# Strassen's seven products for the keys-times-tokens product of tiles 3 to 8

## The chip, the cores and the metric

The kernel runs on the 8 NeuronCores of one Trainium2 chip. Each core computes one of the eight sequences of the batch (4096 tokens of 1024 features) by itself; no data passes between cores. The metric is the device time in microseconds (us) of the slowest core. Engines are called by the profile's names: PE (TensorE), PEld (its weight loads), DVE (VectorE), ACT (ScalarE), POOL (GpSimd), SP (SyncE, which only issues transfers here).

## The reference, cut to what matters

```python
x = x + attn(layernorm(x)); x = x + ffn(layernorm(x))
# attn, xn = layernorm(x), 16 heads of 64, per sequence:
k = relu(xn @ Wk + bk); v = xn @ Wv + bv; q = relu(xn @ Wq + bq); u = xn @ Wu + bu
kv = einsum('nd,ne->de', k, v)          # per head, over all 4096 tokens
kv = clip(abs(kv), .01, 100) * sign(kv)
out = (u * layernorm(q @ kv)) @ Wo + bo
```

Since v is linear in xn, the kernel never forms v. It forms G = xn^T k, a 1024 x 1024 matrix summed over the 4096 tokens, and then kv = G^T Wv per head, plus the sum of the keys times bv. G is the product that the change is about.

## The kernel before, in words

A core works on 8 tiles of 512 tokens (tile t = 0 to 7; the "tiles 3 to 8" of the change are t = 2 to 7). Each engine runs its own list of instructions, written by hand, and semaphores join them (`p_g` counts what PE has finished of G, `v_g` what DVE has evicted of it, `a_k` finished keys, `a_ln` normalised pieces, `p_k` and `v_k` key halves on PE and DVE).

**Key phase.** Per 128 tokens (a "chunk") PE computes two halves of the keys (L391, `key_chunk`), each half in one of banks 2 to 5; DVE adds the bias on the way out to `keys` (L1043, `evict_half`), ACT applies relu (L732), POOL adds the chunk to the running key sum `ks` (L1549). In between DVE and ACT normalise chunks of the tile two ahead (L986, L1020, L723) into `ln_tm`, and SP turns each of them by a transposing transfer (L1441) into `ln1[t % 2]`, where PE reads it about five chunks later. ACT issues the load of x for tile 6 and for tile 7 (`xa`, 2 MB each) at the fourth chunk of tiles 4 and 5's normalising.

**G in two parts.** After tile 1, `gram(0, i)` for i = 0 to 7 sums tiles 0 and 1 for 128 features each; ACT copies it to float32 tiles `gp[i]`. After tile 7, `gram(1, i)` (L416) does tiles 2 to 7: for each i, 24 chunks times two halves of the key columns, 48 matmuls that fill two banks; DVE adds `gp[i]` and writes bfloat16 `gt[i]` (L1053, `evict_g`), while PE goes on with i + 1 in two other banks. `kv_part(i)` (L430) multiplies `gt[i]` by `wv_sb`; these stand between the later `gram(1, i)`.

**Around it.** SP, after the last transposes: the whole-tile transposes of tiles 0 and 1 for the query phase (L1446, L1449), then six stores of normalised tiles 2 to 7 to HBM (L1451, needed again later), then, once all of G is done, the loads of `bo_b`, `xr[0]` and `xr[1]`. POOL, after the last key sum: the loads of `wv` (L1554), `wq` (L1560), `wu` (L1562), each after the one before has landed, and `wo` (L1565) after the last product of kv. PE then starts the query projections (L348) with `wq_sb`. After that come attention's eight tiles and the feed-forward part, in which PE is again nearly always busy.

Of the kernel before, what the change touches and what calls it, by code (L numbers as in the profile page):

```python
# [42 lines left out]
PARTS = ("m3", "m1", "m4", "m5", "m2", "m6", "m7")  # L43

# [28 lines left out]
def build_nc():  # L73
# [65 lines left out]
    ln_tm = [at("ln_tm%d" % i, 4096, BF16, W2O + (24 + 8 * i) * KB) for i in range(6)]  # L139
# [5 lines left out]
    gt = [at("gt%d" % i, 1024, BF16, o) for i, o in enumerate([E2O + 2 * KB] + gpo[:7])]  # L145
# [157 lines left out]
    v_init = sem("v_init")  # L303
# [28 lines left out]
    def pe(e):  # L332
# [66 lines left out]
        def gram(part, i):  # L399

            n = 8 * part + i
            if n < 2:
                e.wait_ge(a_tr, 16)
            elif n < 10:
                e.wait_ge(a_g, 2 * n - 2)
            else:
                e.wait_ge(v_g, 2 * i - 2)
            tiles = range(2, 8) if part else range(2)
            if part and i == 0:
                e.wait_ge(a_ln, 24)  # L410
            for t in tiles:
                for u in range(4):
                    if i == 0:
                        e.wait_ge(a_k, 4 * t + u + 1)
                    for hf in (0, 1):
# [160 lines left out]
        for i in range(8):  # L576
            gram(0, i)
# [13 lines left out]
        for j in range(8):  # L591
            if j == 2:
                kv_part(7)
                kv_bias()
                e.wait_ge(v_g, 14)
# [387 lines left out]
    def dve(e):  # L983
# [751 lines left out]
```

## Time and profile before

| | us |
|---|---|
| median of 3 runs (lowest to highest) | 1436.47 (1433.93 to 1460.18) |
| the profiled execution, its own time | 1436.95 |
| its span on the slowest core (core 1) | 1435.4 |
| spans of the 8 cores | 1422.5 to 1435.4 |
| PE busy / DVE busy / ACT busy / POOL busy | 1405.7 / 1000.5 / 571.1 / 275.9 |
| G of tiles 2 to 7 with its kv parts, on PE | 166.3 to 257.1 |

A busy share says which engine has most work over the whole span, not what a stage waits for; for the stage of the change the engines are read side by side in the timeline. Matmul records last longer than the pace at which they follow each other (379 ns against 216 ns), so a matmul's price is taken from a run of many of them.

### The profile page before, as it was taken

To read this page: it belongs to the slowest core of one execution; us is meant where nothing else is said; L and a number is where in the kernel's file an instruction comes from. 1 tells how busy PE (TensorE), PEld (TensorE's weight loads), DVE (VectorE), ACT (ScalarE), POOL (GpSimd) and SP (SyncE) were. 2 spreads that over 40 slices of the span, in tenths; PEclk is the share of its full clock that TensorE was granted. 3 is DMA by queue.
4 is the path that set the end of the run, shared out by engine and by line. 5 is a ranking of instruction groups with operands and counts; after the bars stand their busy time and mean duration, and the time that the engine had idled before them with its cause. 6 is when DMAs were issued, how large, how long until landed. Compare 5 with 4: busy or idle time off the path is not lost.

```text
span 1435.4 us, 23741 instructions; the slowest of 8 cores (1422.5 to 1435.4 us)
## 1 busy us (share of the span) xinstructions
PE 1405.7 (98%) x7966; PEld 773.6 (54%) x7966; DVE 1000.5 (70%) x1539; ACT 571.1 (40%) x1029; POOL 275.9 (19%) x226
## 2 busy tenths in 40 slices
PE   7999999999999999999999999899999999999998
PEld 4444444444444444444444477377485584784863
DVE  5757311276687776866964988688797787887885
ACT  3667300445654454534013046055073171470640
POOL 0535500243455334500110000000000001000000
PEclk9999999999999999999999999999999999999999
DMA  8668695726984455478887671853925819619344
GB/s 256 208 170 190 113 213 115 191 45 191 191 228 141 118 167 154 119 168 164 148 265 264 185 230 60 234 206 118 278 105 152 293 56 247 252 54 297 150 147 176
DMA packets 140293, 253.26 MB, mean 176 GB/s; under 512 B 95376, under 2 KB 95376, under 8 KB 125584
## 3 DMA queue, kind: packets, MB, share of 16 engines
q1 hardware_dynamic: 125952, 184.63, 43.4%
q0 software_dynamic: 12112, 58.73, 17.6%
q10 hardware_dynamic: 2112, 8.39, 1.9%
q8 instruction: 68, 1.11, 0.3%
q14 instruction: 49, 0.40, 0.1%
HBM read 190.91 MB, written 62.91 MB: 177 GB/s over the span
## 4 chain that ended last, share of the span: by engine, by line
PE 82%; DMA 9%; DVE 3%; issue 2%; ACT 1%; POOL 1%; SPq 1%; DVEq 0%; ACTq 0%; POOLq 0%
PE psum L548 20%; PE psum L655 17%; PE psum L348 14%; PE psum L416 8%; PE psum L633 6%; PE psum L391 5%; PE psum L480 4%; PE psum L497 4%; DMA w<-w1t 3%; DMA w<-w2p_d 2%; DMA w<-w2t 1%; DMA bk_b<-cst_bc 1%; PE psum L457 1%; PE psum L448 1%; DMA x_sb<-x_d 1%
## 5 line engine op out<-in xcount | busy, mean ns | idle before, releaser
L548 PE MATMUL psum<-w,hs 128*128 128x512 bf16 x1120 | 244.0, 379 | 6.6 <-DMA w<-w2p_d 4.1
L964 ACT ACTIVATE h_sb<-x_sb,cf 128x256 bf16<-128x256 f32 x384 | 173.6, 501 | 60.7 <-DVE x_sb L1372 23.1
L953 ACT COPY x_sb<-psum 128x512 f32<-128x512 f32 x144 | 78.5, 574 | 292.8 <-PE psum L655 292.8
L548 PEld LDWEIGHTS psum<-w,hs 128*128 128x128 bf16 x1120 | 109.1, 98 | 140.4 <-issue 9.8
L1292 DVE TENSOR_TENSOR hs<-h_sb 128x2048 bf16<-128x2048 bf16 x70 | 84.2, 1219 | 59.5 <-PE psum L548 41.6
L348 PE MATMUL psum<-ln,wu_sb 128*128 128x512 bf16 x512 | 118.7, 379 | 1.0 <-DVE prod L1150 1.0
L480 PE MATMUL psum<-l3c,w 128*128 128x512 bf16 x512 | 111.2, 379 | 3.0 <-DVE w L1184 3.0
L633 PE MATMUL psum<-wo_sb,prod 128*128 128x512 bf16 x512 | 114.1, 379 | 0.0
L348 PE MATMUL psum<-ln,wq_sb 128*128 128x512 bf16 x512 | 113.1, 379 | 0.0
L416 PE MATMUL psum<-keys,ln_tm 128*128 128x512 bf16 x512 | 111.5, 379 | 0.0
L1306 DVE TENSOR_TENSOR x_sb<-psum,x_sb 128x512 f32<-128x512 f32 x140 | 90.2, 683 | 29.1 <-PE psum L548 26.6
L655 PE MATMUL psum<-xs,w 128*128 128x256 bf16 x768 | 99.5, 273 | 0.0
L391 PE MATMUL psum<-wk_sb,ln 128*128 128x512 bf16 x448 | 97.8, 379 | 1.3 <-DMA ln<-ln_tm 1.1
L548 PE MATMUL psum<-w,h_sb 128*128 128x512 bf16 x448 | 97.8, 379 | 0.0
L884 ACT ACTIVATE h_sb<-psum,cf 128x512 bf16<-128x512 f32 x64 | 43.8, 687 | 133.5 <-PE psum L480 133.3
L655 PE MATMUL psum<-l3c,w 128*128 128x256 bf16 x768 | 91.7, 273 | 0.0
L655 PE MATMUL psum<-l3c,tr 128*128 128x256 bf16 x768 | 91.7, 273 | 0.0
L1646 POOL DMA_DIRECT2D out<-x_sb x31 | 22.2, 717 | 359.4 <-DVE x_sb L1306 284.4
L1150 DVE SCALAR_TENSOR_TENSOR prod<-psum,cf,z 128x512 bf16<-128x512 f32 x64 | 47.8, 749 | 57.5 <-PE psum L348 55.8
L805 ACT ACTIVATE q_sb<-psum,cf 128x512 bf16<-128x512 f32 x64 | 43.4, 682 | 103.9 <-PE psum L348 103.4
L480 PEld LDWEIGHTS psum<-l3c,w 128*128 128x128 bf16 x512 | 50.1, 98 | 63.6 <-issue 3.5
L348 PEld LDWEIGHTS psum<-ln,wu_sb 128*128 128x128 bf16 x512 | 49.9, 98 | 61.6 <-issue 1.5
(132 smaller groups left out, 2098.2 us busy)
## 6 DMA issues: line engine op xcount, KB each, us to landing
w<-w2p_d SPq DMA_DIRECT2D x78, 1024.0 KB, 9.3
x_sb<-x_d POOLq DMA_DIRECT2D x32, 512.0 KB, 7.6
out<-x_sb POOLq DMA_DIRECT2D x31, 512.0 KB, 8.0
ln_d<-ln_tm SPq DMA_DIRECT2D x8, 1024.0 KB, 35.1
xa<-x ACTq DMA_DIRECT2D x4, 2048.0 KB, 10.2
xr<-x SPq DMA_DIRECT2D x4, 2048.0 KB, 12.2
x_sb<-x SPq DMA_DIRECT2D x4, 2048.0 KB, 15.1
w<-w1t POOLq DMA_DIRECT2D x8, 1024.0 KB, 11.5
```

Source lines behind the costliest of these rows:

```text
L348: mm = e.matmul(out, w[:, k * D + j * 128:k * D + (j + 1) * 128], ch(src, k), start=(k == 0), stop=(k == 7), skip_group_check=True)
L391: mm = e.matmul(bank(2 + (n + hf) % 4), ln1[t % 2][:, k * T + u * 128:k * T + (u + 1) * 128], wk_sb[:, k * D + hf * 512:k * D + (hf + 1) * ...
L416: mm = e.matmul(bank((0 if i % 2 else 6) + hf), ln_tm[slot(t)][:, u * D + i * 128:u * D + (i + 1) * 128], k_tm[slot(t)][:, u * D + hf * 51 ...
L480: mm = e.matmul(b, chunk1(jc // 4, jc % 4, k), ch(l3c, k), start=(k == 0), stop=(k == 7), skip_group_check=True)
L497: mm = e.matmul(bank(2 * u + nh), h_sb[:, jc * T + u * 128:jc * T + (u + 1) * 128], w2_sb[s][:, kk * 512:(kk + 1) * 512], start=(n < 2 and ...
L548: mm = e.matmul(bank(2 * (i % 2) + 1 - v), a, unit(t, pos)[:, kk * 512:(kk + 1) * 512], start=(kc == 0), stop=(kc == 15), skip_group_check ...
L633: mm = e.matmul(b, prod[:, k * T + u * 128:k * T + (u + 1) * 128], wo_sb[:, k * D + hf * 512:k * D + (hf + 1) * 512], start=(k == 0), stop ...
L655: mm = e.matmul(out[:, q * 256:(q + 1) * 256], lhs(q, k), rhs(k), start=(first and q == 0 and k == 0), stop=(last and k == 3), skip_group_ ...
L953: e.copy(scratch(d, i), src).then_inc(a_c, 1)
L964: e.activation(h_sb[:, c * T + 256 * th:c * T + 256 * th + 256], scratch(d, i)[:, q * 256:(q + 1) * 256], AF.Gelu, bias=b1s[:, c:c + 1]).t ...
L1292: op(out, x, y).then_inc(v_hs, 1)
L1306: op(y, bank(2 * (i % 2) + 1 - v), y).then_inc(v_y, 1)
```

## The change

G of tiles 2 to 7 is split in halves: the 24 chunks of tokens into 12 and 12 (tiles 2 to 4, tiles 5 to 7), the 1024 features into 512 and 512, the 1024 key columns into 512 and 512. Instead of the eight products of halves, PE computes seven (`gram_product(p)`), each of 12 chunks times 4 blocks of 128 features times 512 key columns, in four banks, alternately banks 6, 7, 0, 1 and banks 2 to 5. Five of their right sides and five of their left sides are sums or differences of halves, made by DVE in bfloat16: `pq[0]` and `pq[1]` (differences of keys, pieces of them made during the last chunks of the key phase by `key_minus`), `pq[2]`, later `pq[1]` again, and six sums written over a half of `lns` (the normalised tiles) or `keys` in place. Products 6 and 7 start on what products 3 and 1 left in their banks. DVE adds each product into the quarters of `gp` that need it (`gram_into`, 40 operations of 128 x 512); the last operation on each quarter writes bfloat16 into free room of `lns`. The kv parts all follow the seventh product: four, two query projections, four, the bias.

Since sums overwrite the normalised tiles, their stores to HBM move ahead, to behind the transposes of two tiles later. The transpose of tile 1 moves behind the fourth product. The loads of `wq` and `wu` now also wait for the first and the sixth product (their room holds `pq`), and those of `bo_b` and `xr` for the kv bias.

```diff
+GPRODS = (3, 4, 6, 2, 1, 5, 7)
+GINTO = {3: ((C12, 1),), 4: ((C11, 1), (C21, 1)), 6: ((C22, 1),), 2: ((C21, 1), (C22, -1)),
+         1: ((C22, 1),), 5: ((C12, 1), (C11, -1)), 7: ((C11, 1),)}
+    pq = [at("pq%d" % i, 6144, BF16, W1O + o * KB) for i, o in enumerate((24, 40, 52))]
...
+        def gram_product(p):
+
+            m = GPRODS[p]
+            if p == 0:
+                e.wait_ge(a_g, 16)
+                e.wait_ge(a_ln, 24)
+                e.wait_ge(v_s, 4)
+            elif p == 1:
+                e.wait_ge(v_k, 72)
+                e.wait_ge(v_s, 7)
+            else:
+                e.wait_ge(v_s, {2: 10, 3: 9, 4: 13, 5: 11, 6: 15}[p])
+                e.wait_ge(v_g, max(gdone[(GPRODS[p - 2], q, 3)] for q, _ in GINTO[GPRODS[p - 2]]))
+            for k in range(12):
...
+                for i in range(4):
+                    mm = e.matmul(gbank(p, i), x_part(m)[:, k, i * 128:(i + 1) * 128],
+                                  k_part(m)[:, k, :], start=(k == 0 and m not in (6, 7)),
+                                  stop=(k == 11), skip_group_check=True)
+            mm.then_inc(p_g, 1)
...
-        for i in range(8):
-            gram(1, i)
-            if i == 3:
-                kv_part(0)
-                kv_part(1)
-            if i >= 3:
-                kv_part(i - 1)
+        for p in range(7):
+            gram_product(p)
+        for i in range(4, 8):
+            kv_part(i)
...
+            if 19 <= c < 23:
+                key_minus(c % 2 == 0, *((0, 4) if c < 21 else (4, 8)))
+        key_minus(0, 8, 11)
+        key_minus(0, 11, 12)
+        key_minus(1, 8, 12)
...
+        e.wait_ge(g_ks, 32)
+        e.wait_ge(v_s, 6)
+        e.tensor_add(b12, b11, b12).then_inc(v_s, 1)
+        e.wait_ge(p_k, 72)
+        e.tensor_add(pieces12(2), a21, a22).then_inc(v_s, 1)
+        into_all(0)
+        e.wait_ge(d_ls[0], 48)
+        e.wait_ge(d_ls[1], 32)
+        e.wait_ge(v_s, 9)
+        e.tensor_sub(a21, a21, a11).then_inc(v_s, 1)
+        e.wait_ge(p_g, 10)
+        e.tensor_add(pieces12(1), a11, a12).then_inc(v_s, 1)
+        into_all(1)
+        e.wait_ge(v_s, 11)
+        e.tensor_add(a11, a11, a22).then_inc(v_s, 1)
+        e.wait_ge(p_g, 11)
+        e.tensor_add(b12, b11, b22).then_inc(v_s, 1)
+        into_all(2)
+        e.wait_ge(d_ls[0], 64)
+        e.wait_ge(d_ls[1], 64)
+        e.tensor_sub(a12, a12, a22).then_inc(v_s, 1)
+        e.tensor_add(b21, b21, b22).then_inc(v_s, 1)
+        for p in range(3, 7):
+            into_all(p)
...
+            if t >= 4:
+                store_ln1(t - 2)
...
+        store_ln1(6)
+        store_ln1(7)
+        e.wait_ge(p_g, 12)
...
-        for t in range(2, NT):
-            e.dma_start(out=rows(ln1_d[t]), in_=rows_sb(ln_tm[slot(t)])).then_inc(d_ls[t % 2], 16)
...
-        e.wait_ge(p_g, 16)
-        e.wait_ge(g_ks, 32)
+        e.wait_ge(p_g, 15)
+        e.wait_ge(p_kk, 1)
...
+        e.wait_ge(p_g, 9)
         e.dma_start(out=wq_sb[:], in_=wq_d).then_inc(d_w["wq"], 16)
         e.wait_ge(d_w["wq"], 16)
+        e.wait_ge(p_g, 14)
         e.dma_start(out=wu_sb[:], in_=wu_d).then_inc(d_w["wu"], 16)
```

PE's list before, at the end of the fourth and at the end of the eighth block of G (`ln_tm_99` to `ln_tm_104` are tiles 2 to 7, each row one tile; `gt_118` to `gt_125` are `gt[0]` to `gt[7]`):

```order
L416 MATMUL psum<-keys,ln_tm_104 128x512 x8
L430 MATMUL psum<-wv_sb,gt_118 128x128 x8
L430 MATMUL psum<-wv_sb,gt_119 128x128 x8
L430 MATMUL psum<-wv_sb,gt_120 128x128 x8
L416 MATMUL psum<-keys,ln_tm_99 128x512 x8
L416 MATMUL psum<-keys,ln_tm_100 128x512 x8
...
L430 MATMUL psum<-wv_sb,gt_124 128x128 x8
L348 MATMUL psum<-ln_0_70,wq_sb 128x512 x16
L430 MATMUL psum<-wv_sb,gt_125 128x128 x8
```

and in the changed kernel, from the last tile of keys on (`pq_100` to `pq_102` are `pq[0]` to `pq[2]`):

```order
L440 MATMUL psum<-wk_sb,ln_1_71 128x512 x64
L485 MATMUL psum<-pq_100,lns 128x512 x48
L485 MATMUL psum<-pq_101,lns 128x512 x48
L485 MATMUL psum<-keys,lns 128x512 x48
L485 MATMUL psum<-keys,pq_102 128x512 x48
...
L485 MATMUL psum<-keys,pq_101 128x512 x48
...
L498 MATMUL psum<-wv_sb,lns 128x128 x32
L397 MATMUL psum<-ln_0_70,wq_sb 128x512 x16
L498 MATMUL psum<-wv_sb,lns 128x128 x32
```

Seven rows of 48 matmuls stand one behind another (`keys,lns` is the third, fifth and seventh) where 48 rows of 8 stood, and the kv products moved behind them.

DVE's list before, from the last evictions of keys to the first four of G:

```order
L1043 TENSOR_TENSOR keys_105<-psum,bk_b_128 128x512 x10
L1053 TENSOR_TENSOR gt0_118<-psum,gp0_110 128x512 x2
L1053 TENSOR_TENSOR gt1_119<-psum,gp1_111 128x512 x2
L1053 TENSOR_TENSOR gt2_120<-psum,gp2_112 128x512 x2
L1053 TENSOR_TENSOR gt3_121<-psum,gp3_113 128x512 x2
```

and in the changed kernel, from the last evictions of keys to the sums behind the second product (`gp_108` to `gp_115` are `gp[0]` to `gp[7]`):

```order
L1109 TENSOR_TENSOR keys<-psum,bk_b 128x512 x2
L1121 TENSOR_TENSOR pq_100<-keys 128x1536
L1121 TENSOR_TENSOR pq_100<-keys 128x512
L1121 TENSOR_TENSOR pq_101<-keys 128x2048
L1204 TENSOR_TENSOR keys<-keys 128x12x512
L1206 TENSOR_TENSOR pq_102<-lns 128x6144
L1136 TENSOR_TENSOR gp_108<-psum,gp_108 128x512
...
L1211 TENSOR_TENSOR lns<-lns 128x12x512
L1213 TENSOR_TENSOR pq_101<-lns 128x6144
...
L1136 TENSOR_TENSOR gp_115<-psum,gp_115 128x512
L1216 TENSOR_TENSOR lns<-lns 128x12x512
L1218 TENSOR_TENSOR keys<-keys 128x12x512
```

Sums of 6144 elements now stand between the evictions, in one list with them (four evictions behind L1206, of which the first is shown; eight behind L1213, of which the last is shown).

SP's list before, in the key phase and after it:

```order
L1441 DMA_TRANSPOSE ln_0_70<-ln_tm_101 128x8x128 x4
L1441 DMA_TRANSPOSE ln_1_71<-ln_tm_102 128x8x128 x4
L1441 DMA_TRANSPOSE ln_0_70<-ln_tm_103 128x8x128 x4
L1441 DMA_TRANSPOSE ln_1_71<-ln_tm_104 128x8x128 x4
L1446 DMA_TRANSPOSE ln_0_70<-ln_d 128x8x512
L1449 DMA_TRANSPOSE ln_1_71<-ln_d 128x8x512
L1451 DMA ln_d<-ln_tm_99 128x4x1024
L1451 DMA ln_d<-ln_tm_100 128x4x1024
```

and in the changed kernel, from the transposes of tile 4:

```order
L1561 DMA_TRANSPOSE ln_0_70<-lns 128x8x128 x4
L1555 DMA ln_d<-lns 128x4x1024
L1561 DMA_TRANSPOSE ln_1_71<-lns 128x8x128 x4
L1568 DMA_TRANSPOSE ln_0_70<-ln_d 128x8x512
L1555 DMA ln_d<-lns 128x4x1024 x2
L1573 DMA_TRANSPOSE ln_1_71<-ln_d 128x8x512
```

Each of the four stores of tiles 2 to 5 now stands in SP's queue ahead of the next tile's transposes; the last two stand behind the transpose of tile 0.

## Rows read from the trace of the kernel before

**Rows 1.** The page: busy time by engine, then the granted clock in 40 slices.

```profile
PE 1405.7 (98%) x7966; PEld 773.6 (54%) x7966; DVE 1000.5 (70%) x1539; ACT 571.1 (40%) x1029; POOL 275.9 (19%) x226
...
PEclk9999999999999999999999999999999999999999
```

**Rows 2.** Two cores: span and mean granted clock.

```profile
core 1: 1435.4 us, clock 0.997
core 2: 1422.5 us, clock 0.998
```

**Rows 3.** Timeline of PE, core 1: start, length, line, what, count [idle before].

```profile
166.33 41.60 PE L416 MATMUL psum<-keys,ln_tm 128*128 128x512 bf16 x192
...
241.53 10.52 PE L416 MATMUL psum<-keys,ln_tm 128*128 128x512 bf16 x48
...
252.34 3.62 PE L348 MATMUL psum<-ln,wq_sb 128*128 128x512 bf16 x16
...
257.13 10.52 PE L348 MATMUL psum<-ln,wq_sb 128*128 128x512 bf16 x48
```

**Rows 4.** Timeline of DVE, end of the key phase and first evictions of G.

```profile
166.60 0.69 DVE L1043 TENSOR_TENSOR keys<-psum,bk_b 128x512 bf16<-128x512 f32 x1 [1.03 <-PE psum L391]
177.03 1.29 DVE L1053 TENSOR_TENSOR gt<-psum,gp 128x512 bf16<-128x512 f32 x2 [9.74 <-PE psum L416]
```

**Rows 5.** DVE by line and form: count, busy, mean ns.

```profile
L1292 DVE TENSOR_TENSOR hs<-h_sb 128x2048 bf16<-128x2048 bf16 x70 | 84.2, 1219 | 59.5 <-PE psum L548 41.6 <-ACT h_sb L884 10.0 <-ACT h_sb L964 7.8
...
L1260 DVE TENSOR_TENSOR hs<-w,w 128x4096 bf16<-128x4096 bf16 x6 | 13.6, 2288 | 21.2 <-DMA w2p_d<-hs 21.2
```

**Rows 6.** Timeline of DVE: four additions from PSUM into float32 in a run.

```profile
735.34 2.48 DVE L1248 TENSOR_TENSOR x_sb<-psum,x_sb 128x512 f32<-128x512 f32 x4 [1.45 <-PE psum L497]
```

**Rows 7.** Timeline of POOL: last key sum, then the weights' loads.

```profile
168.65 2.13 POOL L1549 TENSOR_TENSOR ks<-ks,keys 128x1024 f32<-128x1024 f32 x1 [1.32 <-ACT keys L732]
170.72 0.68 POOL L1554 DMA_DIRECT2D wv_sb<-wv  x1
171.40 1.05 POOL L1557 CAST ksb<-ks 128x1024 bf16<-128x1024 f32 x1
189.60 0.54 POOL L1560 DMA_DIRECT2D wq_sb<-wq  x1 [17.15 <-DMA wv_sb<-wv]
212.79 0.53 POOL L1562 DMA_DIRECT2D wu_sb<-wu  x1 [22.66 <-DMA wq_sb<-wq]
```

**Rows 8.** Timelines of DVE and of POOL at 323 us, one behind the other.

```profile
324.51 3.27 DVE L1175 SCALAR_TENSOR_TENSOR nbt<-mv,rst 128x4 f32<-128x4 f32 x1 [0.80 <-ACT rst L860]
...
323.11 4.64 POOL L1575 TENSOR_TENSOR x_sb<-x_sb,bo_b 128x1024 f32<-128x1024 f32 x2
```

**Rows 9.** Transfers of 108 to 111 us, core 1: median us to landing.

```profile
xa<-x ACTq DMA_DIRECT2D x1, 2048.0 KB, 9.9
ln<-ln_tm SPq DMA_TRANSPOSE x1, 11.2
```

**Rows 10.** Transfers of 111 to 115 us: share of 16 engines by queue, then landing.

```profile
q10 hardware_dynamic: 220, 0.90, 82.8%
q1 hardware_dynamic: 21, 0.01, 0.6%
...
ln<-ln_tm SPq DMA_TRANSPOSE x1, 8.5
```

**Rows 11.** Timelines of ACT (normalising tile 5's first chunk) and of PE.

```profile
111.83 1.23 ACT L723 ACTIVATE ln_tm<-xa,nbt,rst 128x1024 bf16<-128x1024 f32 x1
...
121.11 13.97 PE L391 MATMUL psum<-wk_sb,ln 128*128 128x512 bf16 x64 [1.14 <-DMA ln<-ln_tm]
```

**Rows 12.** Transfers issued from 33 to 36 us, all on SP's queue.

```profile
xa<-x SPq DMA_DIRECT2D x1, 2048.0 KB, 9.9
ln_d<-ln_tm SPq DMA_DIRECT2D x1, 1024.0 KB, 12.5
```

**Rows 13.** Transfers of 190 to 200 us: SP's queue, the stores of L1451.

```profile
q1 hardware_dynamic: 796, 1.58, 87.1%
```

More of the change, by code:

```diff
@@ L272, in slot, with ln_rows, half24, pieces12 @@
         return t - 2 if 2 <= t < 6 else 4 + t % 2
+    def ln_rows(i):
+        return lns.ap().rearrange("p (s c) -> p s c", c=1024)[:, 4 * i:4 * i + 4, :]
+    def half24(buf, rows2, cols2):
+        v = buf.ap().rearrange("p (s c) -> p s c", c=1024)
+        return v[:, 12 * rows2:12 * rows2 + 12, 512 * cols2:512 * cols2 + 512]
+    def pieces12(i):
+        return pq[i].ap().rearrange("p (s c) -> p s c", c=512)
+    def x_part(m):
+        if m in (2, 5):
+            return pieces12(2 if m == 2 else 1)
+        return half24(lns, *{3: (0, 0), 4: (1, 1), 6: (0, 1), 7: (1, 0), 1: (0, 0)}[m])
+    def k_part(m):
+        if m in (3, 4):
+            return pieces12(0 if m == 3 else 1)
+        return half24(keys, *{2: (0, 0), 5: (1, 1), 6: (0, 1), 7: (1, 0), 1: (0, 1)}[m])
+    def gbank(p, i):
+        return bank(((6, 7, 0, 1), (2, 3, 4, 5))[p % 2][i])
+    gdone = {}
+    for p, m in enumerate(GPRODS):
+        for q, sign in GINTO[m]:
+            for i in range(4):
+                gdone[(m, q, i)] = len(gdone) + 1
+    def gt(i, hf):
+        if i < 4 and hf == 0:
+            return lns[:, (12 + i) * 1024 + 512:(12 + i) * 1024 + 1024]
+        n = {(1, 0): 0, (1, 1): 4, (0, 1): 8}[(i // 4, hf)] + i % 4
+        return lns[:, n * 1024 + 512:n * 1024 + 1024]
     def keyed(t, u):
@@ L397, in key_chunk, with gram @@
                     turned(1, u + 1)
-        def gram(part, i):
-            n = 8 * part + i
-            if n < 2:
+        def gram(i):
+            if i < 2:
                 e.wait_ge(a_tr, 16)
-            elif n < 10:
-                e.wait_ge(a_g, 2 * n - 2)
-            else:
[L407 to L411, printed above, removed]
+            else:
+                e.wait_ge(a_g, 2 * i - 2)
+            for t in range(2):
                 for u in range(4):
@@ L576, in pe @@
         for i in range(8):
-            gram(0, i)
+            gram(i)
         for t in range(2, NT):
@@ L592, in pe @@
             if j == 2:
-                kv_part(7)
+                for i in range(4):
+                    kv_part(i)
                 kv_bias()
-                e.wait_ge(v_g, 14)
             b = turn("q", 0, j)
@@ L1106, in dve @@
                 shift1(4 + (c - 3) // 4, (c - 3) % 4)
-        for i in range(8):
-            evict_g(i)
+            if 19 <= c < 23:
[3 more added lines that the diff above has]
+        key_minus(1, 8, 12)
+        a11, a12, a21, a22 = [half24(lns, b, a) for a in (0, 1) for b in (0, 1)]
+        b11, b12, b21, b22 = [half24(keys, b, c) for b in (0, 1) for c in (0, 1)]
+        e.wait_ge(g_ks, 32)
+        e.wait_ge(v_s, 6)
+        e.tensor_add(b12, b11, b12).then_inc(v_s, 1)
[20 more added lines that the diff above has]
+            into_all(p)
         e.wait_ge(a_kv, 4)
```

68 lines of the change are left out of this document (47 added, 21 removed).

## The prediction

> **What bounds the kernel now.** I read the page first: PE is busy 98% of the span at the full granted clock, DVE 70%, POOL 19% [rows 1]. In PE's timeline the stage of the change has no gap: G of tiles 2 to 7 begins at 166.33 us, its last 48 matmuls at 241.53, the first query projections at 252.34, and the projections behind the kv bias at 257.13 [rows 3]. 48 matmuls take 252.34 - 241.53 less the 0.45 us of the eight kv matmuls between, so 10.36 us, or 216 ns each. DVE idles nearly all of the stage: after its last key eviction it waits 9.74 us for the first block of G [rows 4]. So PE alone bounds this stretch, and every microsecond of matmuls taken out of it is gained, as long as nothing else becomes late. What comes behind (attention, the feed-forward part) starts from events of PE, so it moves with it. The slowest core is core 1; core 2 is 13 us shorter [rows 2]. Core 1 is the one I work with, since the metric is the slowest.
>
> **PE's work.** G of tiles 2 to 7 falls from 8 x 48 = 384 matmuls to 7 x 48 = 336 of the same shape. The 48 fewer give -10.36 us. The other matmuls of the stage (64 for kv, 16 for the bias, the query projections) are the same in number. Weight loads stay hidden: before, two neighbouring matmuls use the same left block, but the page counts 7966 loads for 7966 matmuls [rows 1], so nothing was shared that is lost now. Without waits the products would start at 166.33, 176.7, 187.05, 197.4, 207.8, 218.1 and 228.5 and end at 238.85; four kv parts to 240.65, two projections to 244.1, four kv parts and the bias to 246.8, where before it was 257.13.
>
> **DVE's prices.** A sum of 6144 bfloat16 elements isn't in the trace. The nearest rows are 2048 elements at 1219 ns and 4096 at 2288 ns, both with two inputs in SBUF [rows 5]; that is 0.52 ns an element, so 3.36 us for 6144. From below it can't be under 3 x 1219 less two starts of some 0.15 us (1219 ns less 2048 x 0.52), 3.3 us; from above three of the smaller kind, 3.66 us. An eviction from PSUM into float32 costs 2.48 / 4 = 0.62 us in a run [rows 6].
>
> **Does DVE keep up?** Its list has to be followed to each product.
> - In the key phase four pieces of 2048 elements (1.22 us each) go between key evictions, before each of which DVE idles 1.03 us, twice a chunk [rows 4]. They fit; PE has three banks in hand, worth 5 us. Cost nothing. Without that idle time the keys would come late by the same 1.22 us each.
> - The first big sum waits for POOL's last key sum, which ends at 168.65 + 2.13 = 170.8 [rows 7]. Then two sums, four evictions and a third sum: 3 x 3.36 + 2.5 gives 183.4. The third product needs it at 187.05.
> - DVE and POOL disturb each other: an operation on four elements took 3.27 us and ended with POOL's second addition (323.11 + 4.64 = 327.75) [rows 8]. Here POOL's key sums of 2.13 us and its cast of 1.05 us [rows 7] lie beside DVE's pieces and its first sum. I let this cost the bounds 0 and 3.2 us; at the upper one the third sum ends at 186.6, still 0.4 us early. Cost nothing.
> - `pq[1]` is made anew after the second product, so DVE starts again from there at 187.4 (evictions begin 0.3 us after PE's end, as at 177.03 for matmuls that end by 176.7 [rows 3, 4]). Until PE may start the sixth product stand five sums and 20 evictions: 5 x 3.36 + 20 x 0.62 = 29.2, so 216.6. PE wants to start at 218.1. Margin 1.5 us, the smallest in the chain. At 3.66 us a sum it is just used up. On the way the fourth product needs 187.4 + 3.36 + 4.96 = 195.7 (wanted 197.4) and the fifth 204.9 (wanted 207.8).
> - The evictions of the sixth and seventh product end at 233.8 and 241.7, before the kv parts at 238.85 and 244.1.
>
> DVE is thus busy almost without pause from 167 to 217 us, and its cover is thin, but I cost it at nothing.
>
> The Trainium skill (SBUF — State Buffer, Who interferes with whom) says that a VectorE instruction with two inputs in SBUF and a GpSimd one that reads SBUF exclude each other, and the one that issues second waits for the whole of the first. [Rows 8] agrees, with its 3.27 us. By it the sum is the one above, since POOL has no such work between its cast and 267 us.
>
> **Transfers.** Four stores of 1 MB now stand in SP's queue ahead of transposes that PE needs. The queue is already strained twice: with the 2 MB load of x on ACT's queue, tile 4's last transpose took 11.2 us to land and the load 9.9 [rows 9]; in the next 4 us ACT's queue held 82.8% of the engines and SP's 0.6%, and tile 5's first transpose took 8.5 us [rows 10]. PE lost 1.14 us before 121.11 [rows 11]. Tile 5's first transpose is issued when its chunk is normalised, at 111.83 + 1.23 = 113.1 [rows 11], so it landed at 121.6; PE wants it one chunk (16 matmuls, 3.45 us) after 121.11, at 124.6. There are 3 us to spare, and the store of tile 2 now goes in front. Its price: from below 12.5 - 9.9 = 2.6 us, a store that followed a load in one queue [rows 12]; from above 87.1% of 10 us for 1.58 MB, 5.5 us a MB, beside a weight load [rows 13]. I take 3.5, nearer to the first, because the x load is nearly over when the store's turn comes. It costs 0.5 us there, and as much again at tile 6's first transpose, behind the second load of x and the store of tile 3. Together +1 us (bounds 0 and 2 x 2.5 = 5). The stores of tiles 4 and 5 meet no load of x: nothing.
>
> The last two stores are issued near 160 us and are wanted by DVE at 204.9 us; before, they went out beside the weights' loads. SP's transpose of tile 1 goes after the fourth product, at 208; PE wants it at 257.2. `wq` waits for the first product, 177.0, but is issued at 189.60 anyway [rows 7]. `wu` moves from 212.79 [rows 7] to 228.5, lands by 251.2 at `wq`'s 22.66 us, and is wanted after the other 48 matmuls of tile 0's queries and the 64 of tile 1's, 246.8 + 112 x 0.216 = 271 at the earliest. `xr` goes out at 246.8 and is used later still. All nothing.
>
> **Sum.** The profiled execution took 1436.95 us for a span of 1435.4. 1436.95 - 10.36 + 1.0 = 1427.6. The median of the runs is 0.5 us under that execution, so I say 1427.4, 0.6% faster. A measurement of this kernel can tell about 2% from no change, some 29 us, so this counts as within 2%.
>
> **Rivals.**
> 1. *The stores hold up the transposes.* For it: 0.6% of the engines for SP's queue beside a load [rows 10], and the wait PE already has. Against: three free microseconds on core 1, and a core like core 2 without this trouble. At 5.5 us a store PE waits 2.5 us at each of two places: 1436.95 - 10.36 + 5 = 1431.6.
> 2. *DVE is the bound.* Each sum is half as dear again (5 us, as if every one had POOL's kind of wait in it): the third sum ends at 170.8 + 15 + 2.5 = 188.3, the run behind it takes 25 + 12.4 = 37.4 in place of 29.2, and the sixth product starts at 225.7, 7.6 us late: 1435.2 with the 1 us above. It decides from 3.66 us a sum. Against: strided pieces of `h_sb` are read at the same pace [rows 5], and POOL is silent then.
> 3. *The weights come late; slower than before.* `wv` and `wq` are loaded from POOL's queue while DVE now never pauses. If their transfers got nowhere before DVE's run ends at 216.6, `wv` would land 18.3 us later (170.72 to 189.0, before), at 234.9, and `wq` 22.66 us after that, at 258.1. PE wants `wq` at 240.65. It waits 17.5 us: 1445.1 with the 1 us of stores. It decides from `wq` landing 28 us later than now. Against: an addition with two inputs, like those of rows 5, is not known here to stop a load, and only both transfers together would reach PE. The Trainium skill (SBUF — State Buffer, SBUF: two separate sides) warns that a transfer issued by GpSimd starves for descriptors while VectorE runs in a two-port mode; its section Who interferes with whom excepts additions of two tensors. No row here shows either.
> 4. *The change does not save what it says*: the pace gets worse with four banks in turn. At 5% it costs 336 x 11 ns = 3.6 us: 1431.2. Nothing in the rows speaks for it.
>
> **Chances and range.** The forecast with its small waits 66%, its own range 1424 to 1430; rival 1 at 14%, rival 2 at 9%, rival 3 at 4%, rival 4 at 3%; 4% for a slowest core that falls out otherwise. Low end: no wait for transposes (1426.1) less the 2.5 us by which the lowest run lies under the median, 1423.5. High end: it takes in rivals 1 and 4 with as much spread, 1434.5; rival 2's full price and rival 3 stay outside. Over 2% faster needs 29 us, three times what is taken out: 1%. Over 2% slower needs 39 us of new waits, more than rival 3 has: 2%, for what I haven't seen. Within 2%: 97%.
>
> **What would show it.** PE's line of G: 336 matmuls in that stage, 72.5 us without a gap, and the projections behind the bias some 10 us earlier than 257.13. DVE's 6144-element sums at 3.3 to 3.7 us, the first after POOL's last key sum; the last eviction of the fourth product 1.5 us before PE's sixth begins. Transposes of tiles 5 and 6: first chunk's landing up by about 3.5 us and PE waiting under 1 us twice. Wrong is the forecast if PE waits for DVE in the stage (rival 2), for `wq` (rival 3), or loses several microseconds before 166 us (rival 1); or if the spans behind 257 us change by more than the gain itself.

## Result: 0.4% faster, with two thirds of the forecast gain

The changed kernel took 1429.2 us (median of 15 runs) against 1434.62 us for the kernel before on the same chip (15 runs). The ratio is 0.9957 with an interval of 0.9947 to 0.9968, so the change takes off 6.2 us (4.6 to 7.6). Forecast was a gain of 9.4 us against the profiled execution: right in sign and inside the range, but half as large again as what came. In some executions of these kernels the cores of one die run at a lower granted clock and take longer; the ratios leave those out.

The profiled execution after took 1427.01 us, with a span of 1425.5 us on its slowest core, which is now core 7. The first row of its page, beside [rows 1]:

```profile
PE 1397.0 (98%) x7918; PEld 769.3 (54%) x7918; DVE 1052.0 (74%) x1578; ACT 572.6 (40%) x1029; POOL 276.5 (19%) x226
```

48 matmuls fewer, as many weight loads as matmuls again, and some 51 us more work on DVE.

PE's timeline on core 1, the core of [rows 3] (start, length, line, what, count, idle before in brackets; G's products are L485, the keys L440, kv L498, queries L397, the first product with the mean L526):

```profile
120.83 3.61 PE L440 MATMUL psum<-wk_sb,ln 128*128 128x512 bf16 x16 [1.01 <-DMA ln<-lns]
126.89 8.75 PE L440 MATMUL psum<-wk_sb,ln 128*128 128x512 bf16 x32 [2.44 <-DMA ln<-lns]
136.39 34.69 PE L440 MATMUL psum<-wk_sb,ln 128*128 128x512 bf16 x160 [0.75 <-DMA ln<-lns]
170.92 20.88 PE L485 MATMUL psum<-pq,lns 128*128 128x512 bf16 x96
191.64 10.52 PE L485 MATMUL psum<-keys,lns 128*128 128x512 bf16 x48
...
222.72 10.52 PE L485 MATMUL psum<-keys,pq 128*128 128x512 bf16 x48
233.08 10.52 PE L485 MATMUL psum<-keys,lns 128*128 128x512 bf16 x48
243.44 1.95 PE L498 MATMUL psum<-wv_sb,lns 128*128 128x128 bf16 x32
...
251.36 10.52 PE L397 MATMUL psum<-ln,wq_sb 128*128 128x512 bf16 x48
262.82 1.46 PE L526 MATMUL psum<-q_sb,mk 128*128 128x512 bf16 x6 [0.93 <-ACT q_sb L871]
```

Two things are to be read here. **The stage:** 336 matmuls from 170.92 to 243.44 us, 72.5 us, with no bracket in it. The 48 query matmuls begin 251.36 - 170.92 = 80.44 us after the first product; before it was 257.13 - 166.33 = 90.80 [rows 3]. The difference is 10.36 us to the hundredth. **The time ahead of it:** the products begin at 170.92, 4.6 us later than the 166.33 before, because PE now waits for transposed activations three times. Before, it waited 1.14 us once [rows 11]. 10.36 - 4.6 = 5.8 us are left, close to the 6.2 of the ratio. On core 7 it is much the same: the products begin 5.4 us later than before (170.96 against 165.57).

The waits add up to this (microseconds in total, times, longest), on core 1:

```profile
PE psum L440 <- DMA ln<-lns: 4.2, 3, 2.4
```

That is 3.1 us more than before. The other part stands in the second row of the timeline: 32 matmuls took 8.75 us, where 32 at 216 ns are 6.9 (7.05 with the last one's own length). The granted clock of these windows on core 1 (busy time of each engine with counts, then the granted clock, DMA share, GB/s):

```profile
122.00:126.00 4.00, 2.44 (x12) 0.89 (x10) 2.80 (x6) 2.06 (x5) 2.13 (x1) 1.00 1.68 172
126.00:128.00 2.00, 1.11 (x4) 0.47 (x5) 0.04 (x1) 1.89 (x2) 1.04 (x1) 0.87 0.78 283
128.00:130.00 2.00, 2.00 (x6) 0.76 (x5) 0.00 (x0) 0.00 (x0) 1.08 (x1) 0.50 1.03 299
130.00:132.00 2.00, 2.00 (x8) 0.79 (x7) 1.88 (x3) 0.00 (x0) 0.00 (x0) 0.78 0.97 289
132.00:136.00 4.00, 3.64 (x17) 1.47 (x15) 2.94 (x6) 2.69 (x4) 1.66 (x1) 1.00 1.35 222
```

After the pause of 2.44 us TensorE ran at the lower of its two levels (0.50, 1.2 GHz) for a few microseconds, and gave up 1.7 us. 3.1 + 1.7 is 4.8, against 4.6 us of later start.

Why the transposes were late shows in the transfers from 111 to 115 us, the stretch of [rows 10], on core 7 (packets, MB, share of 16 engines by queue; then each transfer's size and microseconds to landing). q10 is ACT's queue with the load of x, q1 is SP's:

```profile
q10 hardware_dynamic: 245, 1.00, 93.8%
q1 hardware_dynamic: 41, 0.01, 1.2%
issues: line engine op xcount, KB each, median us to landing
ln_d<-lns SPq DMA_DIRECT2D x1, 1024.0 KB, 14.8
ln<-lns SPq DMA_TRANSPOSE x1, 12.8
```

The store of tile 2 was issued at 110.59 us, landed 14.8 us later, and tile 5's first transpose behind it took 12.8 us. The same transpose on this core before, and then on core 1 in the changed kernel:

```profile
ln<-ln_tm SPq DMA_TRANSPOSE x1, 9.0
ln<-lns SPq DMA_TRANSPOSE x1, 13.6
```

So core 7 has 3.8 us more (12.8 against 9.0) and core 1 has 5.1 more (13.6 against the 8.5 of [rows 10]), where the forecast had 3.5. Nor was the load of x nearly over when the store's turn came: it was issued at 109.28 us, 1.3 us ahead of the store, and took 9.7 us to land.

Not every core has this. Cores 0, 3, 5 and 6 wait 0.7 to 1.0 us in this phase and reach the product with the mean at 254.3 to 255.8 us; cores 2 and 4 at 259.2 and 260.2, cores 1 and 7 at 262.8. The metric takes the slowest, so the last ones count.

One caution on single executions. The two profiled ones differ by 9.9 us, which looks like the forecast's 9.4 and isn't. Core 1 reached the product with the mean 5.8 us earlier (268.59 before). Behind that point PE's waits there summed to 11.8 us before and 4.1 us after, in lines that the change does not touch: mostly for DMAs of second weights and for DVE in the feed-forward part. In another execution of the changed kernel, reported among the experiments, they came to 2.5 us. Such waits come and go from one execution to the next, so I take the size of the gain from the ratio and its place from the start of the stage.

### The profile page after: what moved, and what is told of

The parts are those of the page before. It is cut to its first block, busy times and chain, and to the rows that moved or that the text cites. A ratio compares the mean times of both kernels' runs of the same rounds, so it can differ in the third digit from the quotient of the medians.

```text
span 1425.5 us, 23707 instructions; the slowest of 8 cores (1412.5 to 1425.5 us)
## 1 busy us (share of the span) xinstructions
PE 1397.0 (98%) x7918; PEld 769.3 (54%) x7918; DVE 1052.0 (74%) x1578; ACT 572.6 (40%) x1029; POOL 276.5 (19%) x226
## 3 DMA queue, kind: packets, MB, share of 16 engines
q1 hardware_dynamic: 125952, 184.63, 43.8%
## 4 chain that ended last, share of the span: by engine, by line
PE 89%; DMA 7%; DVE 2%; issue 1%; SPq 1%; ACT 0%; DVEq 0%; POOL 0%; ACTq 0%; POOLq 0%
PE psum L617 23%; PE psum L721 21%; PE psum L397 15%; PE psum L699 7%; PE psum L549 5%; PE psum L485 5%; PE psum L440 5%; PE psum L566 4%; DMA w<-w1t 2%; PE psum L459 2%; DMA w<-w2p_d 1%; DMA w<-w2t 1%; PE psum L526 1%; PE psum L517 1%; DMA ln<-lns 1%
## 5 line engine op out<-in xcount | busy, mean ns | idle before, releaser
L397 PE MATMUL psum<-ln,wu_sb 128*128 128x512 bf16 x512 | 118.7, 379 | 1.0 <-DVE prod L1267 1.0
L397 PE MATMUL psum<-ln,wq_sb 128*128 128x512 bf16 x512 | 113.1, 379 | 0.0
L1423 DVE TENSOR_TENSOR x_sb<-psum,x_sb 128x512 f32<-128x512 f32 x140 | 90.3, 685 | 27.8 <-PE psum L617 25.3
L440 PE MATMUL psum<-wk_sb,ln 128*128 128x512 bf16 x448 | 99.7, 384 | 4.5 <-DMA ln<-lns 4.5
L617 PE MATMUL psum<-w,h_sb 128*128 128x512 bf16 x448 | 97.8, 379 | 0.0
L397 PEld LDWEIGHTS psum<-ln,wu_sb 128*128 128x128 bf16 x512 | 50.0, 98 | 61.6 <-issue 1.5
L699 PEld LDWEIGHTS psum<-wo_sb,prod 128*128 128x128 bf16 x512 | 50.1, 98 | 60.4 <-issue 0.3
L397 PEld LDWEIGHTS psum<-ln,wq_sb 128*128 128x128 bf16 x512 | 49.9, 98 | 58.7
## 6 DMA issues: line engine op xcount, KB each, us to landing
x_sb<-x SPq DMA_DIRECT2D x4, 2048.0 KB, 13.9
```

Of the source, the lines that this page charges most:

```text
L397: mm = e.matmul(out, w[:, k * D + j * 128:k * D + (j + 1) * 128], ch(src, k), start=(k == 0), stop=(k == 7), skip_group_check=True)
L440: mm = e.matmul(bank(2 + (n + hf) % 4), ln1[t % 2][:, k * T + u * 128:k * T + (u + 1) * 128], wk_sb[:, k * D + hf * 512:k * D + (hf + 1) * ...
L617: mm = e.matmul(bank(2 * (i % 2) + 1 - v), a, unit(t, pos)[:, kk * 512:(kk + 1) * 512], start=(kc == 0), stop=(kc == 15), skip_group_check ...
L699: mm = e.matmul(b, prod[:, k * T + u * 128:k * T + (u + 1) * 128], wo_sb[:, k * D + hf * 512:k * D + (hf + 1) * 512], start=(k == 0), stop ...
L1423: op(y, bank(2 * (i % 2) + 1 - v), y).then_inc(v_y, 1)
```

## Experiments

The account to be tested: PE's gain is whole; the four stores that now stand among SP's transposes cost waits on the late cores, and a wait of over 2 us can cost the granted clock besides. Against it stand: the loss comes from something else in the change (DVE's list, POOL and DVE locking each other), or the slower clock has another cause.

### The stores behind all key transposes

```
-            if t >= 4:
-                store_ln1(t - 2)
+        for t in (2, 3, 4):
+            store_ln1(t)
+        e.wait_ge(d_ls[0], 48)
+        e.wait_ge(d_ls[1], 32)
+        for t in (5, 6, 7):
+            store_ln1(t)
         e.wait_ge(p_k, keyed(6, 3))
-        e.wait_ge(d_ls[0], 16)
         e.dma_start(out=chunks(ln1[0]), in_=ln1_d[0], transpose=True).then_inc(d_l1[0], 16)
-        store_ln1(6)
-        store_ln1(7)
```

> The changed kernel, but with the stores of tiles 2 to 7 all behind the last key transpose (2, 3, 4, then a wait for them, then 5, 6, 7, then the transpose of tile 0). Theory A (the early stores hold up the transposes of tiles 5 and 6, and PE's longest wait also lowers its granted clock for some 4 us): PE's waits for transposes fall from 4.5 us (core 7) and 4.2 (core 1) to the 1 to 2 us of before, the granted clock stays at 1.00 in the key phase, the products begin near 166 us on a core of the late kind, and the time falls by 3 to 4.5 us against the change, ratio to before 0.993 (if the sums don't wait for the stores). Theory B (key phase late for another reason: DVE's pieces or POOL): waits for transposes stay at 4 us, ratio 0.996. Risk: the third product waits for DVE, whose sum over the tiles waits for stores 2 to 4.

Measured: 1469.3 us, ratio 1.0239 (1.02 to 1.0278), **34 us slower**. The key phase did what was expected: on core 7 the waits for transposes fell from 4.5 to 2.1 us and the products began at 165.29 us. The time went away behind it. PE's waits on core 7 from 160 to 290 us:

```profile
PE psum L397 <- DMA wq_sb<-wq: 20.3, 1, 20.3
PE psum L485 <- issue: 12.2, 1, 12.2
PE psum L498 <- DMA wv_sb<-wv: 11.3, 1, 11.3
```

The 12.2 us fall inside a product and the trace names nothing that PE waited for; their cause is open. With 43.8 us of waits, 5.7 us of earlier start and the slow clock behind each pause, core 7 reached the product with the mean at 307.34 us, 44.5 us later than in the change. The transfers issued from 165 to 180 us there:

```profile
ln_d<-lns SPq DMA_DIRECT2D x3, 1024.0 KB, 12.3
wv_sb<-wv POOLq DMA_DIRECT2D x1, 2048.0 KB, 93.3
ln<-ln_d SPq DMA_TRANSPOSE x1, 97.8
```

The transpose of all of tile 0 went out with them at 168 us and was in flight together with `wv`, and the two needed 97.8 and 93.3 us, while the late stores landed in 12.3 us each; in the changed kernel `wv` lands 13.9 us after its issue. From 210 to 263 us SP's queue held 97.9% of the engines and moved 0.31 MB in that time. In the changed kernel tile 0's transpose is issued at 159.40, lands 9.8 us later, and `wv` is issued at 175.60: 6 us lie between. Not every core lost by it: on core 3 the two took 54.9 and 49.8 us, on core 2 40.0 and 28.7, and PE lost nothing there.

### The same, with tile 0's transpose behind `wq`

```
         e.wait_ge(p_k, keyed(6, 3))
-        e.wait_ge(d_ls[0], 16)
+        e.wait_ge(d_w["wq"], 16)
         e.dma_start(out=chunks(ln1[0]), in_=ln1_d[0], transpose=True).then_inc(d_l1[0], 16)
```

(with the stores as in the experiment above)

> The late stores once more, and the whole-tile transpose of tile 0 only after the load of wq has landed (about 212 us), so that no transpose is in flight beside a weight load of POOL's queue. In the run with late stores the load of wv took 93 us and that transpose 98 us. Theory C (a transpose beside a weight load makes both collapse): wv lands in 14 to 20 us, wq in 15 to 23 us, PE waits for neither, waits for key transposes stay at 0 to 2 us, ratio to before 0.992 to 0.994. Theory D (the late stores themselves slow the weights): wv takes 40 us or more, ratio over 1.00.

Measured: 1428.2 us, ratio 0.9948 (0.9935 to 0.9961). The stores are as late as before, the transpose is alone, and the 34 us are gone. The transfers issued from 165 to 215 us on core 7:

```profile
ln_d<-lns SPq DMA_DIRECT2D x3, 1024.0 KB, 11.7
wv_sb<-wv POOLq DMA_DIRECT2D x1, 2048.0 KB, 20.4
wq_sb<-wq POOLq DMA_DIRECT2D x1, 2048.0 KB, 15.8
ln<-ln_d SPq DMA_TRANSPOSE x2, 8.0
```

So the late stores alone do not stall `wv` (20.4 us with the three of them in flight); the stall needs the transpose beside the load from POOL's queue. Whether those two stall without the stores near them was not run, and what the hardware does with the two isn't shown. Expected was 0.992 to 0.994, and the version isn't separated from the change: the key phase is better (waits of 2.1 and 2.2 us on cores 0, 5 and 7), but PE then waits longer for DVE's first product of attention (1.8, 3.3 and 3.0 us there, where it is 1.0 in the change on cores 1 and 7).

### The early stores alone, in the kernel before

```
+            if t >= 4:
+                e.dma_start(out=rows(ln1_d[t - 2]), in_=rows_sb(ln_tm[slot(t - 2)])).then_inc(d_ls[t % 2], 16)
...
-        for t in range(2, NT):
+        for t in (6, 7):
```

> The kernel before with one part of the change alone: the stores of tiles 2 to 5 behind the transposes of tiles 4 to 7. Theory A: PE waits for transposes 4 to 4.5 us on a late core (before 1.3 to 2.0) and the granted clock falls behind the longest wait; the product of tiles 2 to 7 begins near 171 us in place of 166; time 3 to 5 us over before, ratio 1.002 to 1.0035. Theory B: ratio 1.000.

Measured: 1437.72 us, ratio 1.0029 (1.0012 to 1.0046), so **4.2 us slower** (1.7 to 6.6), without any product over halves. PE on core 0:

```profile
119.53 10.52 PE L391 MATMUL psum<-wk_sb,ln 128*128 128x512 bf16 x47 [1.67 <-DMA ln<-ln_tm]
134.32 3.51 PE L391 MATMUL psum<-wk_sb,ln 128*128 128x512 bf16 x10 [4.27 <-DMA ln<-ln_tm]
138.06 32.65 PE L391 MATMUL psum<-wk_sb,ln 128*128 128x512 bf16 x147 [0.22 <-issue]
170.76 4.48 PE L416 MATMUL psum<-keys,ln_tm 128*128 128x512 bf16 x20
```

PE waits 5.9 us for transposes, and G begins at 170.76 us, where the latest cores of the kernel before stand near 166.3 [rows 3]. Cores 2, 5 and 6 wait 4.9 to 5.8 us, the other four 1.0 to 1.7. With it the account closes: -10.36 us for PE's work, +4.2 for the stores, -6.2 measured. With 1.7 to 6.6 us for the stores, that it closes to the tenth is luck. The kept trace shows the place of the loss and not its size: it is of the fastest execution of this version (1431.33 us), and on the four late cores PE's waits behind the product with the mean sum to 2.3 to 2.6 us, where the late cores of the kernel before had 6.4 to 11.8.

### The stores in places without a load of x

```
-            if t >= 4:
+            if t < 4:
+                e.wait_ge(d_ls[t % 2], 16)
+                store_ln1(t)
+            if t >= 6:
                 store_ln1(t - 2)
```

> The changed kernel with the stores placed where no load of x runs: tiles 2 and 3 right behind their own transposes, tile 4 behind those of tile 6, tile 5 behind those of tile 7. Theory A: PE's waits for transposes fall to 1 to 2 us, no drop of the granted clock, ratio 0.993, as in the run with late stores. If it is not the meeting with the load of x but any store in the queue, the waits move to tiles 6 and 7 and the ratio stays at 0.9957.

Measured: 1424.32 us, ratio 0.9942 (0.9919 to 0.9965). Waits for transposes are 0 to 1.1 us on seven cores. Core 1 is the exception:

```profile
120.03 13.97 PE L440 MATMUL psum<-wk_sb,ln 128*128 128x512 bf16 x64 [1.43 <-DMA ln<-lns]
136.20 32.93 PE L440 MATMUL psum<-wk_sb,ln 128*128 128x512 bf16 x144 [2.20 <-DMA ln<-lns]
168.97 6.21 PE L485 MATMUL psum<-pq,lns 128*128 128x512 bf16 x28
```

After 1.43 us the 64 matmuls keep their pace (13.97 us). After 2.20 us 144 of them take 32.93 us in place of 31.24: 1.7 us again. The expected ratio was 0.993; the interval holds that and the change's 0.9957 as well, so the waits are gone from seven cores in the trace, and the time isn't separated from the change's.

### Loads of x behind the transposes too

```
-                if c in (6, 10):
-                    load_x((21 + c) // 4)
...
+            if t in (4, 5):
+                e.dma_start(out=rows_sb(xa[t % 2]), in_=rows(x_d[t + 2])).then_inc(d_xa[t % 2], 16)
```

(added to the placing above; SP issues these loads, no longer ACT)

> As the run before it, and the loads of x for tiles 6 and 7 issued by SP behind the fourth transpose of tiles 4 and 5, in place of ACT. Theory A: that transpose now lands in 3 to 4 us in place of 11, the first one of the next tile lands behind the load, some 10 us after it, just in time; PE's waits for transposes 0 to 1 us on late cores, ratio 0.992. Rival: the load now stands ahead of the next tile's first transposes, which land later than before, and PE waits there as long: ratio 0.993 or more.

Measured: 1427.07 us, ratio 0.9929 (0.9909 to 0.9949). PE waits 1.6 us for a transpose on core 2, and 1.2 to 1.4 us on cores 1, 5 and 7, where the trace names DVE. On core 7, PE's row and the landing of tile 5's first transpose, which SP issued at 112.47 us:

```profile
123.92 41.60 PE L440 MATMUL psum<-wk_sb,ln 128*128 128x512 bf16 x192 [1.23 <-DVE keys L1107]
ln<-lns SPq DMA_TRANSPOSE x1, 11.2
```

112.47 + 11.2 is 123.67, and the 192 matmuls that begin at 123.92 are those of tiles 5 to 7. So this too is a wait for a transpose, now behind the load of x in SP's queue: the rival of the expectation, at 1.2 to 1.4 us. Run once more on another chip, beside the changed kernel:

> The version with placed stores and x behind the transposes once more, beside the changed kernel on the same chip. Theory A: ratio to before 0.992 to 0.994, below the changed kernel's by 0.002 to 0.004.

1425.31 us, ratio 0.9943 (0.9929 to 0.9958), this time with 1.5 to 2.1 us of waits for transposes on three cores and 1.4 us on core 4, again under DVE's name. The ratio is 0.0009 below the change's and not 0.002 to 0.004. The changed kernel itself, in the same runs:

> The changed kernel once more, as the neighbour of the two other runs: ratio to before 0.995 to 0.997, PE's waits for key transposes 2.5 to 4.5 us on the late core of each pair, and the granted clock at half for some 4 us on a core where one wait is over 2 us.

1425.77 us, ratio 0.9952 (0.9937 to 0.9967), with waits of 5.4 us on core 1, 4.2 on core 3, 5.6 on core 4 and 4.9 on core 6 (there under DVE's name, at the times when the transposes land), and 0.6 to 1.6 on the other four. The waits are there again, on partly other cores. Between this version and the change lies 1 us, well inside the intervals: the better placing takes waits away in the trace, but the runs don't separate its time from the change's.

The same holds of all versions with late or placed stores. Their ratios, other than the first's, are 0.9929 to 0.9948; the whole 10.36 us would be 0.9928, and the change has 0.9952 and 0.9957. So the price of the early stores is measured by putting them into the kernel before, and no version shows that taking them out gives all of it back.

### One wait less behind the stage

```
         e.wait_ge(d_w["wu"], 16)
+        e.wait_ge(d_xr[0], 16)
         e.dma_start(out=wo_sb[:], in_=wo_d).then_inc(d_w["wo"], 16)
```

(added to the version above)

> The version with placed stores and x behind the transposes, and POOL issues the load of wo only after xr[0] has landed. In the changed kernel both go out within 1 us and xr[0] lands 23 us later; POOL's additions to it (9.3 us) then end at 284 us, and in the faster versions they reach into DVE's z operations, with two inputs in SBUF, and PE waits 1.3 to 3.3 us at the third product with wu in place of 1.0. Theory: xr[0] lands in 10 to 13 us, POOL's additions begin near 257 to 260, PE's wait there is 1.0 us on all cores, wo lands by 280 (wanted near 295): 0 to 1.5 us faster than the run with x behind, ratio to before 0.992 or 0.9925. Rival: wo comes too late, and PE waits for it ahead of its first product: slower than that run.

Measured: 1424.24 us, ratio 0.9942 (0.9929 to 0.9955). POOL's addition to `xr` begins at 260.70 us on core 7, in place of 270.39 in the version without this edit and 275.15 in the change, and PE's wait for DVE's product is 1.0 us on all cores. The time is that of the version without this edit, and not the 0.992 or 0.9925 expected. The wait for DVE's product was 1.0 to 1.3 us without it too, so there was nothing to win.

### More work on DVE ahead of the fourth product's evictions

```
         e.tensor_add(b21, b21, b22).then_inc(v_s, 1)
+        for n in range(8):
+            e.bn_stats(out=bn[:, 6 * n:6 * n + 6], in_=gp[0][:, 0:512]).then_inc(v_x, 1)
```

> The changed kernel with eight statistics operations on 128 x 512 (about 0.64 us each, 5.1 us in all) put into DVE's list ahead of the evictions of the fourth product. In the changed kernel those end 2.4 us before PE's sixth product. If DVE's list has this margin and no more, PE waits 5.1 - 2.4 = 2.7 us ahead of the sixth product, once, and the stage is longer by that. If the evictions are not what PE waits for there, nothing changes.

Measured in one execution: 1437.42 us. DVE on core 7, then PE:

```profile
214.86 4.83 DVE L1225 BATCH_NORM_STATS2 bn<-gp 128x6 f32<-128x512 f32 x8
219.61 2.47 DVE L1134 TENSOR_TENSOR lns<-psum,gp 128x512 bf16<-128x512 f32 x4
222.00 2.47 DVE L1138 TENSOR_TENSOR gp<-gp,psum 128x512 f32<-128x512 f32 x4
```

```profile
211.78 10.52 PE L485 MATMUL psum<-keys,lns 128*128 128x512 bf16 x48
224.62 12.21 PE L485 MATMUL psum<-keys,pq 128*128 128x512 bf16 x48 [2.31 <-DVE gp L1138]
236.66 10.52 PE L485 MATMUL psum<-keys,lns 128*128 128x512 bf16 x48
```

4.8 us of extra work made PE wait 2.31 us for exactly the evictions that the forecast named, so about 2.5 us of slack stood there. And the product behind the pause took 12.21 us in place of 10.52, 1.7 us more, while the DMA engines were all but idle (share 0.00 to 0.04 from 222 to 228 us): the granted clock was 0.50 from 226 to 228 us. So the slow clock does not need a transfer. It does not always come either. The same pause of 2.31 us stands on all eight cores, and the product behind it is slow on cores 0 and 7 alone. The other six are like core 1:

```profile
224.39 10.52 PE L485 MATMUL psum<-keys,pq 128*128 128x512 bf16 x48 [2.31 <-DVE gp L1138]
```

### POOL's key sums left out

```
-        for n in range(32):
+        for n in range(19):
             key_sum(n)
```

(and the two waits for them likewise; the sum of the keys of the last 13 chunks is missing from the output)

> The changed kernel without POOL's key sums of the last 13 of 32 chunks (the key sum in the bias of kv leaves these out). If DVE's long operations were waits for POOL, the two pieces of 512 and 2048 fall from 3.49 us to about 1.6, the first 6144-element sum from 4.18 to 3.36 and the first piece of 2048 from 1.56 to 1.22; the third sum then ends 2 to 3 us earlier before the third product (now 1.9 us before it). If they are long for another reason they stay. The time does not change either way by over 1 us, since PE waits for none of it.

Measured in one execution: 1432.65 us. DVE on core 2:

```profile
171.59 1.85 DVE L1121 TENSOR_TENSOR pq<-keys 128x512 bf16<-128x512 bf16 x2 [0.46 <-ACT keys L798]
173.37 3.35 DVE L1204 TENSOR_TENSOR keys<-keys 128x6144 bf16<-128x6144 bf16 x1
```

In the changed kernel, with POOL's sum (173.28, 2.38 us) and its cast (176.28, 1.35 us) beside them, the same two rows on core 7 read:

```profile
173.24 3.49 DVE L1121 TENSOR_TENSOR pq<-keys 128x512 bf16<-128x512 bf16 x2 [0.46 <-ACT keys L798]
176.66 4.18 DVE L1204 TENSOR_TENSOR keys<-keys 128x6144 bf16<-128x6144 bf16 x1
```

DVE loses 1.6 us with the sum and 0.8 us with the cast, 2.5 us in all, and PE doesn't notice. The Trainium skill (SBUF — State Buffer, Who interferes with whom) says that a VectorE instruction with two inputs in SBUF and a GpSimd one that reads SBUF exclude each other for a whole instruction; the two traces agree, 3.49 against 1.85 us.

### Pauses of PE by waits for other engines

```
+            if u == 0 and t == 3:
+                e.wait_ge(v_k, n)
+            if u == 0 and t == 4:
+                e.wait_ge(a_k, 4 * t)
+            if u == 0 and t == 6:
+                e.wait_ge(g_ks, 4 * t)
```

(in the kernel before, ahead of the key matmuls of a chunk)

> The kernel before with three pauses put before PE's key chunks: ahead of tile 3 until the half before is evicted (about 1 us), ahead of tile 4 until ACT has finished the chunk before (about 2.2 us), ahead of tile 6 until POOL has added it (about 4.4 us). Theory: PE loses only the pause itself in the first case; behind the longest the granted clock falls to half and costs as much again, some 2 us; for the one of 2.2 us it could be either. Rival: the granted clock stays at 1.00 after all of them, and the slow matmuls of the changed kernel came from the transfers.

Measured in one execution: 1449.34 us. PE on core 7:

```profile
94.34 13.97 PE L397 MATMUL psum<-wk_sb,ln 128*128 128x512 bf16 x64 [1.41 <-DVE keys L1049]
110.87 29.26 PE L397 MATMUL psum<-wk_sb,ln 128*128 128x512 bf16 x128 [2.56 <-ACT keys L738]
145.01 20.19 PE L397 MATMUL psum<-wk_sb,ln 128*128 128x512 bf16 x86 [4.88 <-POOL ks L1555]
```

The pause of 1.41 us leaves 64 matmuls at 13.97 us, the regular pace. After 2.56 us 128 take 29.26 us in place of 27.8, and after 4.88 us 86 take 20.19 in place of 18.7. That is about 1.5 us for either on this core, whether ACT or POOL causes the pause. As in the experiment on DVE, the fall need not come. All eight cores have the pause of 2.56 us, and on cores 1 and 3 the clock stays at 1.00; core 1:

```profile
112.47 27.93 PE L397 MATMUL psum<-wk_sb,ln 128*128 128x512 bf16 x128 [2.56 <-ACT keys L738]
```

Nor is the price fixed. After the pause for POOL (4.5 us on core 5, 4.9 on the others) the clock fell on all eight cores, and on core 3 128 matmuls took 2.7 us more than 27.8:

```profile
147.73 30.51 PE L397 MATMUL psum<-wk_sb,ln 128*128 128x512 bf16 x128 [4.89 <-POOL ks L1555]
```

## Why the forecast was right, and where it was off

- **PE's work: right.** 48 matmuls at 216 ns, 10.36 us forecast, 10.36 measured between the products' start and the query matmuls, without a gap.
- **DVE's prices: right.** A sum of 6144 elements took 3.35 us (3.36 forecast), strided or not; four evictions 2.48 us.
- **DVE's list: right, and safer than forecast.** The run of five sums and 20 evictions took 28.4 us on core 7 (191.95 to 220.35) where 29.2 was forecast. PE began the sixth product at 222.76, so the margin was 2.4 us and not 1.5. The extra work in the experiment used it up and gave 2.31 us of wait: rival 2's place was right, its price didn't come.
- **POOL and DVE: inside the bounds.** 2.5 us, with 0 and 3.2 given, and free as forecast: the third sum ended at 189.77 on core 7, 1.9 us before the third product.
- **Weights: nothing, as forecast.** `wq` was issued at 190.22 on core 7 and `wu` at 233.82, and PE waited for neither. Rival 3 by its own mechanism did not occur: DVE's unbroken run did not hold up `wv` (13.9 us). A stall of the same two weights does exist, but by another cause, as the first experiment showed, and the change passes it by 6 us.
- **Transfers, the step that failed.** "It costs 0.5 us there, and as much again at tile 6's first transpose. Together +1 us (bounds 0 and 5)." Measured on core 1: 3.1 us more of waits, and a start of the products 4.6 us later, near the upper bound and rival 1's price of 5. The price of a store was too low: behind it the first transpose of tile 5 took 5.1 us more on core 1, in place of 3.5, and PE waited 2.44 us for it in place of 0.5. The reason given for the low price, that the load of x is nearly over at the store's turn, did not hold: the store was issued 1.3 us behind a load that took 9.7. (By count of matmuls, 16 a chunk and 64 a tile, PE's three waits on core 1 are for tile 4's last chunk, as before, tile 5's first and tile 5's third.) The third chunk brought 0.75 us that the forecast didn't have; at tile 6's first, where it had 0.5, PE didn't wait. And **the sum had no term for the clock**: the wait of 2.44 us brought 1.7 us more at the lower level, on core 1 and on core 7 alike; with pauses of that length it could also have stayed away. The stores of tiles 4 and 5, costed at nothing, did cost nothing: they stand in the same places in the version whose first two are moved, and there seven cores waited 1.1 us at most.
- **The time: in part luck.** The gain was 6.2 us (4.6 to 7.6). That holds rival 1's 5.4 and not the forecast's 9.4, and rival 1's sign, several microseconds lost ahead of the products, is there. The time still came out near 1427.4 us because the sum starts from an execution of 1436.95 us, 2.3 above the median of the 15 runs before; from that median the same terms give 1425.3, where 1429.2 was measured. (The last step of the sum has a slip besides: 1427.6 less 0.5 is 1427.1.) The range held because its high end took in rival 1, with a price of a store from the far row [rows 13]: 5.5 us, and core 1 measured 5.1.

What stays open: when a pause of 2 to 3 us costs the clock, and which cores come late. In each of these traces some cores are several microseconds behind the others in the key phase, and they are not always the same ones.

## What to carry to other kernels

When a change frees an engine and moves transfers for it, price each moved transfer at the worst place of the queue it enters, on the slowest core, and not on the average one: here four stores of 1 MB gave back some 40% of the gain (1.7 to 6.6 of 10.36 us). Where the matmuls behind it bound the kernel, give a wait of TensorE of 2 to 3 us a second price: some 1.7 us of slow clock with a chance of about one half. A wait above 3.3 us had that price here each time, up to 3.0 us. Before a DMA transpose of a whole tile is moved, look at what POOL's queue loads at that time.

## What the runs showed of the hardware

- **Clock after a pause.** Counted over all cores of all these traces, from 40 us on: behind 106 pauses of TensorE of 1.30 to 1.93 us the granted clock stayed at 1.00; behind 38 of 66 pauses of 2.00 to 3.04 us, and behind all 39 of 3.34 us and more, it was at the lower of its two levels (0.50) for a few microseconds. The length alone does not decide: 2.31 us cost the clock on two of eight cores, 2.56 us on six of eight. By the granted clock behind it, a fall after a pause of 2.0 to 2.9 us cost 1.4 to 1.7 us, and one after 2.9 to 5 us cost 1.5 to 3.0.
- **Transpose beside a load from POOL's queue.** A transpose of 1 MB and a load of 2 MB in flight together needed 97.8 and 93.3 us (core 7), 54.9 and 49.8 us (core 3) or 40.0 and 28.7 us (core 2, the least), with stores of 1 MB near them, where they take 9.8 and 13.9 us apart.
- **Transposes beside a load from ACT's queue.** The load held 93.8% of the engines, the transposes 1.2%, and a single one, behind a store of 1 MB, took 12.8 us; without the store it took 9.0.
- **A landed transpose under another name.** PE's waits of 1.2 to 1.4 us that the traces put down to DVE's key evictions end some 0.25 us after a transpose lands (123.67 and 123.92 us on core 7 with the loads of x behind).
